# A graph network's message pass: one ScalarE loop turn for sixteen groups, and part of the shift on GpSimd

## What was changed

ACT's loop over the message pass runs 8 turns of 16 groups where it ran 64 turns of 2. POOL, after its multiplication of a group, waits for it and adds the shift to chunks 0 to 3; DVE adds it to chunks 4 to 12. POOL now raises `s_mul` twice a group, and the counts that SP, DVE and POOL hold on follow.

```diff
@@ -14,6 +14,7 @@
 ITERS = GROUPS // 2
 CA = (C + 1) // 2
 CB = C - CA
+CS = 4
 W = 128
 TB = 7
 NB = NT // TB
@@ -1082,7 +1083,7 @@
             with sp.Fori(0, n_win) as w:
                 with sp.Fori(0, ITERS) as i:
                     for h in range(2):
-                        hold(sp, s_mul, 2 * (w * ITERS + i) + h + 1)
+                        hold(sp, s_mul, 2 * (2 * (w * ITERS + i) + h) + 1)
                         sp.dma_start(ebuf[:, h, :, :].rearrange("p c f -> p (c f)"),
                                      group(edge_h, 2 * i + h)).then_inc(s_hl[h], 16)
             store(sp, d_l1, tab_l2)
@@ -1158,14 +1159,18 @@
             gather(pool, p_edge, n_win, 1, tab_l1, s_eh, (before, 0))
 
             pool.wait_ge(s_bn, 10)
-            pool.sem_inc(s_mul, 2)
+            pool.sem_inc(s_mul, 4)
             with pool.Fori(0, n_win) as w:
                 with pool.Fori(0, ITERS) as i:
                     for h in range(2):
                         hold(pool, s_hl[h], 16 * (w * ITERS + i + 1))
                         hold(pool, s_msg, 2 * (w * ITERS + i) + h + 1)
+                        q = 2 * (w * ITERS + i) + h
                         pool.tensor_tensor(emsg[:, h, :, :], ebuf[:, h, :, :],
                                            bn[:, 1:2, :].to_broadcast([P, C, H]), ALU.mult).then_inc(s_mul, 1)
+                        hold(pool, s_mul, 2 * q + 5)
+                        pool.tensor_tensor(emsg[:, h, 0:CS, :], emsg[:, h, 0:CS, :],
+                                           bn[:, 3:4, :].to_broadcast([P, CS, H]), ALU.add).then_inc(s_mul, 1)
             pool.wait_ge(s_table, tables + 1)
             if early:
                 gather(pool, p_att, n_win, 1, tab_l2, p_att.summed, (before, 1), to=near)
@@ -1291,10 +1296,12 @@
                 S.activation(bn[:, 2, :], bn[:, 1, :], ACT.Sqrt, bias=eps[:, :]).then_inc(s_bn, 1)
 
                 act.sem_inc(s_msg, 2)
+
                 with act.Fori(0, n_win) as w:
-                    with act.Fori(0, ITERS) as i:
-                        for h in range(2):
-                            q = 2 * (w * ITERS + i) + h
+                    with act.Fori(0, ITERS // 8) as i:
+                        for v in range(16):
+                            h = v % 2
+                            q = w * GROUPS + 16 * i + v
                             hold(act, s_mad, q + 1)
                             hold(act, p_msg.summed, q + 3)
                             S.activation(gath[:, h, :, 0:H], emsg[:, h, :, :], ACT.Silu).then_inc(s_msg, 1)
@@ -1711,9 +1718,9 @@
                 dve.wait_ge(s_bn, 10)
 
                 def shift_acts(dve, k, h):
-                    hold(dve, s_mul, 2 * k + h + 3)
-                    V.tensor_tensor(emsg[:, h, :, :], emsg[:, h, :, :], bn[:, 3:4, :].to_broadcast([P, C, H]), ALU.add)\
-                        .then_inc(s_mad, 1)
+                    hold(dve, s_mul, 2 * (2 * k + h) + 6)
+                    V.tensor_tensor(emsg[:, h, CS:C, :], emsg[:, h, CS:C, :],
+                                    bn[:, 3:4, :].to_broadcast([P, C - CS, H]), ALU.add).then_inc(s_mad, 1)
 
                 add_windows(dve, p_msg, n_win, before, scale=shift_acts)
 
```

## The computation

```python
def _mlp(h, W, b, gamma, beta):
    h = h @ W + b
    mu = jnp.mean(h, axis=0)
    var = jnp.var(h, axis=0)
    h = (h - mu) * jax.lax.rsqrt(var + EPS) * gamma + beta
    return h * jax.nn.sigmoid(h)
row, col = (edge_index[0], edge_index[1])
msg = _mlp(jnp.concatenate([x[row], edge_attr], axis=1), W1, b1, g1, be1)
sums = jax.ops.segment_sum(msg, col, num_segments=N)
```

## Where the time went without the edit

| what | value |
| --- | --- |
| time, median of 3 runs | 8106.75 us (8106.02 to 8112.06) |
| profiled execution, its own time | 8111.15 us |
| its span | 8109.2 us, mean granted TensorE clock 0.811 |
| busy over the span: PE, DVE, ACT, POOL | 69%, 35%, 16%, 44% |
| message pass in the span | about 3934 to 4431 us, 64 pairs of groups |
| busy in 4200 to 4300 us: PE, DVE, ACT, POOL | 78.75, 82.27, 40.00, 54.47 us |
| granted TensorE clock in 4200 to 4300 us | 1.00 |
| L1167 POOL multiplication, x128 | min 1932, median 1954, max 2134 ns |
| L1715 DVE shift, x128 | min 1005, median 1019, max 1316 ns |
| L1300 ACT SiLU, x128; ACT_TABLE_LOAD, x64 | median 897 ns; 1283 ns |

### Profiler output for the unedited kernel

One profiled execution on the slowest core, in us unless ns is written; L12 is line 12 of the kernel. 1 busy time (PEld: TensorE's weight loads), 2 busy tenths in 40 slices (PEclk: granted clock), 3 DMA queues, 4 the chain that ended last, 5 costly groups with the idle time before them and its releaser, 6 DMA issues.

```text
span 8109.2 us, 167112 instructions
## 1 busy us (share of the span) xinstructions
PE 5607.7 (69%) x64897; PEld 5069.6 (63%) x64897; DVE 2809.8 (35%) x5081; ACT 1285.3 (16%) x1599; POOL 3574.9 (44%) x3542
## 2 busy tenths in 40 slices
PE   6999979984454445444677635665656656999997
PEld 5999959982233333322576525555656656999996
DVE  6999821110000000000588334444444444111002
ACT  3777720000000000000243400000000000000001
POOL 2111000007777777777554067777777772000000
PEclk9999979996666666666899557777777778999996
DMA  4444418873333333333332013433333434998993
GB/s 121 185 181 183 177 58 265 261 227 82 80 83 79 83 79 83 79 84 79 93 113 89 15 38 87 111 107 99 107 99 107 110 96 143 291 291 280 291 290 91
DMA packets 522582, 1097.93 MB, mean 135 GB/s; under 512 B 150990, under 2 KB 330192, under 8 KB 509440
## 3 DMA queue, kind: packets, MB, share of 16 engines
q1 hardware_dynamic: 216192, 767.24, 29.3%
q10 hardware_dynamic: 197184, 211.90, 8.1%
q0 software_dynamic: 108896, 114.33, 7.2%
HBM read 871.53 MB, written 221.62 MB: 135 GB/s over the span
## 4 chain that ended last, share of the span: by engine, by line
POOL 35%; PE 28%; issue 17%; DVE 2%; DMA 2%; ACT 2%; POOLq 0%; DVEq 0%; ACTq 0%; SPq 0%; PEldq 0%
POOL gath L331 35%; PE banks L830 20%; PE banks L349 2%; PE banks L940 1%; PE banks L505 1%; DMA gath<-tab_l,idx 1%; PE banks L517 1%; DVE area L1715 1%; ACT gath L1300 1%; PE banks L930 1%; PE banks L497 1%; DVE area L547 0%; ACT area L1271 0%; DMA gath<-counts 0%; PE banks L1441 0%
## 5 line engine op out<-in xcount | busy, mean ns | idle before, releaser
L331 POOL DMA_INDIRECT gath<-tab_l,idx x3328 | 3148.4, 946 | 2216.6 <-DMA idx<-src_idx 1202.9
L1449 PE MATMUL banks<-area,ones 128*128 128x448 f32 (+1 forms) x1040 | 678.1, 826 | 1104.9 <-DVE area L1687 1081.8
L940 PE MATMUL banks<-oneh,gath 128*64 128x128 f32 x3328 | 684.7, 398 | 895.8 <-DMA gath<-tab_l,idx 895.8
L940 PEld LDWEIGHTS banks<-oneh,gath 128*64 128x64 f32 x3328 | 648.0, 216 | 920.4 <-DMA gath<-tab_l,idx 920.4
L1449 PEld LDWEIGHTS banks<-area,ones 128*128 128x128 f32 x1040 | 310.6, 314 | 1433.7 <-issue 1433.4
L1687 DVE TENSOR_TENSOR area<-gath,banks 128x448 f32<-128x448 f32 (+1 forms) x256 | 139.0, 584 | 1944.8 <-DMA gath<-tab_l,idx 1944.8
L790 ACT CAST wide<-banks 128x784 uint16<-128x784 f32 x784 | 651.1, 858 | 222.7 <-PE banks L747 222.7
L759 PE MATMUL banks<-feat,wide 128*128 128x129 f16 x9604 | 671.4, 220 | 0.3 <-ACT wide L790 0.3
L759 PEld LDWEIGHTS banks<-feat,wide 128*128 128x128 fp8e4 x9604 | 606.9, 97 | 0.6 <-issue 0.5
L830 PE MATMUL banks<-wide,gath 128*128 128x128 f16 x9604 | 567.0, 222 | 40.2 <-DMA gath<-counts 20.2
L830 PEld LDWEIGHTS banks<-wide,gath 128*128 128x128 fp8e4 x9604 | 554.2, 99 | 42.8 <-issue 42.2
(11 more groups left out here) (235 smaller groups left out, 6951.2 us busy)
## 6 DMA issues: line engine op xcount, KB each, us to landing
gath<-counts SPq DMA_DIRECT2D x294, 784.0 KB, 4.4
oneh<-counts SPq DMA_DIRECT2D x294, 784.0 KB, 4.4
counts<-wide SPq DMA_DIRECT2D x98, 1568.0 KB, 5.2
gath<-counts ACTq DMA_DIRECT2D x98, 784.0 KB
area<-counts ACTq DMA_DIRECT2D x98, 784.0 KB, 5.5
area<-edge_feat SPq DMA_DIRECT2D x128, 448.0 KB, 4.4
gath<-tab_l,idx POOLq DMA_INDIRECT x3328
edge_h<-area ACTq DMA_DIRECT2D x128, 416.0 KB, 5.1
```

Of the source, the lines that this page charges most:

```text
L331: pool.indirect_dma_start(out=to[:, h, c, 0:H], out_offset=None, in_=table[:, :], in_offset=bass.IndirectOffsetOnAxis(ap=idx[:, slot, c:c ...
L940: last = T.matmul(window[h][0:H, :], near[:, h, c, :], oneh[:, h, c, :], start=(c == 0), stop=(c == C - 1))
L1449: ins = T.matmul(bank[n][:, 0:(hi - lo) * H], ones[:, :], src[:, lo:hi, :].rearrange("p c f -> p (c f)"), start=first and lo == 0, stop=la ...
```

## Expected

Four limits of 5.5 to 6.0 us a pair, PE's 5.89 the floor, gave 6.15 us, 6.3 on the mean with the remaining loads, against 7.52. Saving 64 x 1.2, about 77 us: 8030 us, range 8003 to 8056.

## Timing with the edit

Run time stayed within half a per cent, up by 0.21%.

The changed kernel takes 8126.15 us, the median of 40 runs (8116.94 to 8134.57); the kernel before takes 8108.58 us in the 40 runs beside them (8101.93 to 8114.72). The ratio is 1.0021, with a 95% interval from 1.0016 to 1.0026. The change costs 17.6 us, where a gain of 77 us was forecast.

The account below looks back on a forecast made before the run.

Parts of the forecast that it names:

- this conflict: Message pass: GpSimd works beside DVE's shift more often, where the shift took 1.23 instead of 1.01 us.
- the 2.03 us put down for a multiplication: GpSimd in the message pass: one group's multiplication; with the small addition, two groups are 5.5 us.
- each load of 1.28 us: ScalarE's table loads in the message pass: 56 of 64 removed, each said to set the pair's pace.
- the ring: Per pair: DVE shift, table load, SiLU, PE's 26 matmuls, DVE window addition, next shift; 7.52 us, about 5.95 after.
- PE's 5.89 us a pair: TensorE's matmuls in the message pass, claimed as the floor of a pair after the change.
- GpSimd's addition: GpSimd adds 256 elements of a group's shift: about 0.65 us, plus a short wait for its own result.
- DVE's shorter shift: DVE's shift of 576 elements, not 832: 0.7 to 0.75 us, so DVE's work falls to about 5.7 us a pair.
- The loads from memory: Message pass: multiplication of 2.03 us plus issue and landing of about 3.6 us, a limit of 5.7 us.
- The way that the prediction named for a slower time: GpSimd's small addition costs about 2 us with its wait; GpSimd needs 8.1 us a pair, about 8145 us total.

## Looking back

### Why the prediction was wrong

**The main cause.** The forecast was 8030 us, 77 us faster; the change made the kernel 17.6 us slower. GpSimd's multiplication and DVE's addition of the shift, each with all operands in SBUF, exclude each other: the one that starts later waits for the end of the other. After the change 117 of 128 shifts started inside a multiplication; the median shift took 1.95 us, where the same instruction took 0.74 us when it ran free. With nothing changed but the shift's row, put in PSUM so that DVE reads only one operand from SBUF, the changed kernel took 8054.6 us, 72 us less, and the shift took 0.75 us. The Trainium skill, SBUF — State Buffer, section "Who interferes with whom", states this rule: a DVE instruction with two SBUF inputs contends with a GpSimd instruction that reads SBUF, and the second one waits fully. These traces agree, with a shift that ends 0.61 us after the multiplication's end. That it is the number of SBUF operands, and not the one tile that held both the scale and the shift, is not shown by these runs alone.

**The step that failed.** The prediction saw this conflict in the profile ("the shift took 1.23 instead of 1.01 us") and put about 0.2 us a pair on it, 13 us in all, as if it were a small slowdown that grows with the overlap. Measured, this term was 72 us, 1.1 us a pair. The 1.23 us were already the whole mechanism, in the timeline of the kernel before:

```profile
4204.52 0.90 ACT L1300 ACTIVATE gath<-area 128x832 f32<-128x832 f32 x1
...
4204.90 1.01 DVE L1715 TENSOR_TENSOR area<-area,bn 128x832 f32<-128x832 f32 x1
...
4205.59 4.03 POOL L1167 TENSOR_TENSOR area<-area,bn 128x832 f32<-128x832 f32 x2 [3.50 <-ACT gath L1300]
...
4206.16 0.90 ACT L1300 ACTIVATE gath<-area 128x832 f32<-128x832 f32 x1 [0.75 <-DVE area L1715]
...
4210.42 1.88 DVE L372 TENSOR_TENSOR oneh<-banks,dst_f 128x1664 f32<-128x1664 f32 x1
```

The multiplications ended at 4209.62, and the shift that had started at 4209.28 ended at 4210.51, 0.89 us later, about its own length. Only 0.34 us of the multiplication had been left. With the loop of sixteen groups alone the same shift started 1.36 us before a multiplication's end, and it too ended 0.88 us after it: its end follows the multiplication's end and not the length of the overlap. GpSimd's side was in the forecast unseen: the 2.03 us put down for a multiplication held such a wait too, and were 1.95 us with the row in PSUM alone. Read like that, the row says that a shift can lose up to 1.94 us, and the question becomes when a shift starts and not how much work both engines have.

**Why removing waits made the overlap worse.** Before, the table load delayed the first SiLU of every pair of groups. The SiLUs then ended 1.64 us apart, the two multiplications ran back to back while DVE made a one-hot and waited for PE, and of two shifts one ran free and one met the last 0.34 us (62 of 128 shifts took over 1.2 us). With the load gone, SiLUs come evenly, each lets the next multiplication go, and that lies across the next shift, which the next SiLU needs. A ring, a chain of waits that comes back to its start, has closed over one group: 0.90 + 0.18 + 1.94 + 0.61 + 0.26 = 3.89 us, 7.78 us a pair against 7.52. The loop of sixteen groups alone gave 8152.5 us, 44 us slower than before, with a ring of 4.15 us. So the part of the change that looked like a sure gain is enough for the damage, and the part on GpSimd, beside it, takes 26 us of it back by a shorter shift. Without the loop of sixteen GpSimd's part does not help: alone it gave 8164.5 us. Its addition pushes the second multiplication of a pair across the next shift, which costs about half of those 56 us; the other half comes with TensorE's granted clock, 0.90 in the pass instead of 1.00, and why it fell is open.

**The table loads were over-priced.** The prediction held each load of 1.28 us to be wholly on the ring, 72 us in all, and left the one-hot out of it. The way from the shift to PE is double: load and SiLU on ACT, and the one-hot of 1.88 us on DVE. The load counts only as far as the first is the longer, 0.64 us in the kernel before (SiLU ended at 4212.94, the one-hot at 4212.30). With the exclusion out of the way the 56 loads were worth 26 us (8096.0 us with them, 8070.0 us without) and not 72. The prediction then took PE's 5.89 us a pair for the floor, but in the changed kernel with the row in PSUM PE waits 0.7 to 0.8 us a pair for the one-hot, and a pair takes 6.58 us. Even without the exclusion the change brings 54 us and not 77: 12 from the exclusion that the kernel before had already (8096.0 us with the row in PSUM alone), 26 from the table loads, and 15 from moving part of the shift (8070.0 to 8054.6 us). Of the 96 us between forecast and result 72 thus go with the exclusion, and about 25 would have been missed without it.

**What held.** GpSimd's addition took 0.72 us where it ran free (0.65 estimated), with 0.18 us of wait for its own result, and DVE's shorter shift 0.74 us (0.7 to 0.75 estimated). The loads from memory, whose ring was put at 5.7 us a pair, did not bind. The way that the prediction named for a slower time had GpSimd's small addition at about 2 us, by a fixed price or the conflict with DVE; it took 1.02 us in the steady pattern, and the time was lost on DVE's side of the same conflict.

### What to carry to other kernels

Before work is moved between GpSimd and VectorE, or a wait beside them is removed, look for VectorE instructions that read two operands from SBUF and mark where GpSimd's lie: a VectorE instruction that takes longer than its shortest twin and ends a fixed time after a GpSimd instruction was held up here, by up to 1.2 us, and a wait of the whole GpSimd instruction (1.94 us) is possible by the same reading. Putting one small, constant operand in PSUM took it away here for one copy. A delay that looks like waste may keep two such instructions apart (without 56 table loads this kernel was 44 us slower), and one that runs beside other work of the same ring is worth only what it outlasts that work by.

### What the runs showed of the hardware

- The exclusion works both ways and by the instruction: DVE's addition of 576 elements took 0.74 us free and 1.95 us behind a multiplication, and GpSimd's addition of 256 elements took 0.72 us free and 1.02 us when the shift was in its way. DVE's one-hot, with one operand in PSUM, took 1.88 us in all kernels, whatever GpSimd did.
- Held-up time counts as busy: DVE showed 98 us busy in 100 with less work than in the kernel before, which showed 84. A busy engine there was a sign of a conflict and not of a limit.
- With GpSimd's addition alone the granted TensorE clock in the pass went from 1.00 to 0.90. In 4200.5 to 4205.5 us it was 0.66 on the mean, between the levels of 1.2 and 2.4 GHz, and 52 matmuls took 7.56 us instead of 5.89. It was so in every execution: over the whole kernel the mean was 0.806 or 0.807 in all four, and 0.809 to 0.814 in every execution of the other kernels. Ahead of it PE had sat idle for 2.09 us, and 1.33 us ahead of the pairs that followed at full clock; but some pairs behind an idle time of 2.09 us also ran in 5.89 us, so what makes the clock fall stays open.
